# Two-layer block on one core: the queries' output product in rounded parts, with work moved between engines

## The edit

Four things. The output product becomes three products of rounded parts (high x high, high x low, low x high), for which VectorE makes the low part of each turned tile and of each combined matrix. VectorE no longer adds the output row: ScalarE copies it out of the accumulator and GpSimd adds the row. The scaling of the sums goes from VectorE to ScalarE. And ln2_b times its gate is added to x by GpSimd in the stage of the keys; x is then written to DRAM group by group and read back in the networks, since the low parts take its place in SBUF.

```diff
 # keys: SyncE and GpSimd
+                    sp.wait_ge(x_shifted, n + 1)
+                    sp.dma_start(f.x_dram[n], g.x[:, n * G:(n + 1) * G, :].rearrange("p j d -> p (j d)")).then_inc(x_kept, 16)
...
+                    pool.tensor_tensor(x, x, ln2_b[:, n // 2:n // 2 + 1, :].to_broadcast([P, G, D]), ALU.add).then_inc(x_shifted, 1)
...
                     add_features(n)
+                    if n + 1 < NG:
+                        shift_x(n + 1)
 # queries: GpSimd
-                for n in range(NG):
-                    pool.wait_ge(normed, n + 4)
-                    x = g.x[:, n * G:(n + 1) * G, :]
-                    pool.tensor_tensor(x, x, mod[:, n // 2:n // 2 + 1, SA, :].to_broadcast([P, G, D]), ALU.add)
...
+                for i in range(NT):
+                    pool.wait_ge(out_copied, i + 1)
+                    if i % G == 0:
+                        pool.wait_ge(h_in[i // G % HQ], 16 * (i // G // HQ + 1))
+                    row = hq[:, i // G % HQ, i % G, :]
+                    pool.tensor_tensor(row, q_out[:, i % 2, :], row, ALU.add).then_inc(finished, 1)
 # queries: VectorE
-                def finish(i):
-                    dve.wait_ge(out_done, i + 1)
...
-                    dve.tensor_tensor(row, out_ps[:, i % 2, 0:D], row, ALU.add).then_inc(finished, 1)
+                def cross_low(i):
+                    dve.wait_ge(crossed_out, i + 1)
+                    if i >= 2:
+                        dve.wait_ge(out_done, i - 1)
+                    dve.tensor_tensor(qnT_lo[:, i % 2], turn_ps[:], qnT[:, i % 2].bitcast(F32), ALU.subtract).then_inc(crossed_low, 1)
+
+                def combined_low(b):
+                    for half in range(2):
...
+                        dve.wait_ge(kv_out_ready, 2 * b + half + 1)
+                        dve.tensor_tensor(kv_out_lo[b % 2][:, chunks, :], slot(...), kv_out(b)[:, chunks, :].bitcast(F32), ALU.subtract).then_inc(kv_low, 1)
...
                     if 0 <= s + 1 < NT:
                         normalise(s + 1)
+                    for b in range(B):
+                        if kv_step(b) == s - 1:
+                            combined_low(b)
                     if i < NT:
                         diag(i)
-                    if 0 <= s - 2 < NT:
-                        finish(s - 2)
+                    if 0 <= s < NT:
+                        cross_low(s)
                     if i < NT:
                         shift(i)
 # queries: ScalarE
+                def scale_sums(b):
+                    for k in range(KD):
+                        part = f.sums[:, b, k, :]
+                        act.activation(part, part, ACT.Identity, scale=alpha[:, b:b + 1], bias=eps_sum[:, b, k:k + 1]).then_inc(scaled, 1)
+
+                def copy_out(i):
+                    act.wait_ge(out_done, i + 1)
+                    if i >= 2:
+                        act.wait_ge(finished, i - 1)
+                    act.activation(q_out[:, i % 2, :], out_ps[:, i % 2, 0:D], ACT.Copy).then_inc(out_copied, 1)
 # queries: TensorE
                     for c in range(CH):
-                        last = pe.matmul(out_ps[:, i % 2, 0:D], qnT[:, i % 2, c, :], kv_out(i // TB)[:, c, :], start=(c == 0), stop=(c == CH - 1))
+                        pe.matmul(into, qnT[:, i % 2, c, :], high[:, c, :], start=(c == 0), stop=False)
+                        pe.matmul(into, qnT[:, i % 2, c, :], low[:, c, :], start=False, stop=False)
+                        last = pe.matmul(into, qnT_lo[:, i % 2, c, :], high[:, c, :], start=False, stop=(c == CH - 1))
 # networks: SyncE and VectorE
+                for n in range(NG):
+                    sp.dma_start(g.x[:, n * G:(n + 1) * G, :].rearrange("p j d -> p (j d)"), f.x_dram[n]).then_inc(x_in[n], 16)
...
                 def finish(n):
                     dve.wait_ge(out_rstd, n + 1)
+                    dve.wait_ge(x_in[n], 16)
```

More of the change, by code:

```diff
@@ L1432 @@
 SUMS_AT, WV_AT = 77056, 212704
+X_AT, WIDE_AT = 16512, 158976
 ROWS_AT_STEP, WEIGHTS_AT_STEP = NT - 5, NT - 5
 TURN_AT_STEP = NT - 2
+ROWS_BACK = 6
 Q_AHEAD = 2
@@ L1489, in performer_keys @@
         first_sum = t.sb("k_first_sum", [P, G, KD])
+        ln2_b = t.sb("k_ln2_b", [P, B, D])
         next_raw = [dash[:, NG % 2, KD * i:KD * (i + 1), :] for i in range(2)]
@@ L1506, in performer_keys @@
         own, next_in = mk.sem("k_dve"), mk.sem("qw_in")
+        ln2_in, ln2_gated, x_shifted, x_kept = mk.sem("k_ln2_in"), mk.sem("k_ln2_gated"), mk.sem("k_x_shifted"), mk.sem("k_x_kept")
         hT_out, next_hT_in = [mk.sem("k_hT_out0"), mk.sem("k_hT_out1")], mk.sem("q_first_hT_in")
@@ L1540, in _ @@
                 load(1)
+                for b in range(B):
+                    sp.dma_start(ln2_b[:, b, :], a["L1_attn_ln2_b"].partition_broadcast(P)).then_inc(ln2_in, 16)
                 for n in range(NG):
@@ L1561, in _ @@
                 sp.wait_ge(next_hT_in, 32)
+                sp.wait_ge(x_kept, 16 * NG)
             @block.gpsimd
@@ L1599, in add_features, with shift_x @@
                         pool.tensor_tensor(k_all[:], k_all[:], e[:, j, :], ALU.add).then_inc(added if j < tiles - 1 else all_ready, 1)
+                def shift_x(n):
+                    if n:
+                        pool.wait_ge(h_ready, n)
+                    else:
+                        pool.wait_ge(tile_h, G)
+                        pool.wait_ge(ln2_gated, 1)
+                    x = g.x[:, n * G:(n + 1) * G, :]
+                    pool.tensor_tensor(x, x, ln2_b[:, n // 2:n // 2 + 1, :].to_broadcast([P, G, D]), ALU.add).then_inc(x_shifted, 1)
                 for j in range(G):
@@ L1604, in _ @@
                 power(1)
+                pool.wait_ge(ln2_in, 16 * B)
+                pool.tensor_tensor(ln2_b[:], ln2_b[:], mod[:, :, GA, :], ALU.mult).then_inc(ln2_gated, 1)
+                shift_x(0)
                 for n in range(NG):
@@ L1958, in performer_queries @@
         e, prod, squares = f.wide[:, 0, 0:3, :], f.wide[:, 0, 3, :], f.wide[:, 1, 3, :]
-        qnT = f.wide[:, 1, 0:2, :].rearrange("p i (c n) -> p i c n", c=CH)
+        qnT = nc.alloc_sbuf_tensor_at("qnT_hi", [P, 2, CH, P], F32R, offset=WIDE_AT + SLAB // 2 * G)
         kv = f.wide[:, 1, 2, :].rearrange("p (c n) -> p c n", c=CH)
@@ L1966, in performer_queries @@
         slot = lambda u: ring[:, u % 2, :]
-        kv_out = lambda b: f.sums[:, b].rearrange("p k n -> p (k n)").rearrange("p (c d) -> p c d", c=CH)
-        kv_in, ln2_in, ln2_gated = mk.sem("kv_in"), mk.sem("ln2_in"), mk.sem("ln2_gated")
+        at = lambda name, shape, offset, dt: nc.alloc_sbuf_tensor_at(name, shape, dt, offset=X_AT + offset)
+        kv_out_hi = [nc.alloc_sbuf_tensor_at(f"kv_out_hi{b}", [P, CH, D], F32R, offset=SUMS_AT + b * SLAB) for b in range(B)]
+        kv_out = lambda b: kv_out_hi[b]
+        kv_out_lo = [at(f"kv_out_lo{i}", [P, CH, D], i * SLAB, F32R) for i in range(2)]
+        qnT_lo, q_out = at("qnT_lo", [P, 2, CH, P], 2 * SLAB, F32R), at("q_out", [P, 2, D], 3 * SLAB, F32)
+        kv_in, ln2_in, out_copied = mk.sem("kv_in"), mk.sem("ln2_in"), mk.sem("q_out_copied")
+        crossed_low, kv_low = mk.sem("qnT_low"), mk.sem("kv_out_low")
         h_in, y_out = [mk.sem(f"q_h_in{i}") for i in range(HQ)], f.y_out
@@ L1978, in performer_queries @@
             mk.sem("kv_out_done"), mk.sem("kv_out_ready"))
-        own, gate_in = mk.sem("q_dve"), mk.sem("gate_in")
+        own, gate_in, eps_ready = mk.sem("q_dve"), mk.sem("gate_in"), mk.sem("q_eps_ready")
         nf = f.early
@@ L1985, in performer_queries @@
                                                                mk.sem("q_net_high"), mk.sem("q_net_low"))
-        freed = {"query": squared, "dash": shifted, "kv": kv_ready, "out": kv_out_ready}
+        freed = {"query": squared, "dash": shifted, "kv": kv_ready, "out": kv_low}
         by_head = lambda ap: ap.rearrange("p (h m) -> p h m", h=H)
@@ L2008, in _ @@
                 for b in range(B):
-                    sp.dma_start(mod[:, b, SA, :], a["L1_attn_ln2_b"].partition_broadcast(P)).then_inc(ln2_in, 16)
-                for b in range(B):
                     sp.dma_start(mod[:, b, CA, :], a["L1_attn_ln2_g"].partition_broadcast(P)).then_inc(ln2_in, 16)
@@ L2028, in _ @@
             def _(pool):
[L2029 to L2033, removed]
-                for n in range(NG):
-                    pool.wait_ge(normed, n + 4)
-                    x = g.x[:, n * G:(n + 1) * G, :]
-                    pool.tensor_tensor(x, x, mod[:, n // 2:n // 2 + 1, SA, :].to_broadcast([P, G, D]), ALU.add)
-                for i in range(2):
-                    pool.wait_ge(rows_var, i + 1)
-                    rsqrt_rows(pool, nf.rstd, nf.var, g.minus_half, G, rows_rstd)
+                pool.wait_ge(ln2_in, 16 * B)
+                pool.tensor_tensor(mod[:, :, CA, :], mod[:, :, GA, :], mod[:, :, CA, :], ALU.mult)
+                for i in range(NT):
[4 more added lines that the diff above has]
```

(53 more changed lines are left out.)

## What the kernel has to compute

```python
q, k, v = (einsum('bnd,dhk->bnhk', x, W) for W in (Wq, Wk, Wv))      # 16 heads of 64
qf, kf = feats(q, proj, True), feats(k, proj, False)                  # exp(dash - diag - max) + 1e-6
kv = einsum('bnhm,bnhd->bhmd', kf, v)
attn = einsum('bnhm,bhmd->bnhd', qf, kv) / einsum('bnhm,bhm->bnh', qf, sum(kf, axis=1))[..., None]
out1 = layernorm(x + einsum('bnhd,hdo->bno', attn, Wo), ln1_g, ln1_b)
enc  = layernorm(out1 + elu(out1 @ W1 + b1) @ W2 + b2, ln2_g, ln2_b)
...
x = x + ga * enc        # here ln2_b times ga is added to x ahead of time
x = x + gb * ffn(layernorm(x) * (1 + cb) + sb)
```

## The kernel as it stood

| what | value |
|---|---|
| median of 3 runs | 1596.75 us (1593.96 to 1601.59) |
| profiled execution, its own time | 1591.25 us |
| its span | 1589.3 us |
| busy share: PE, DVE, ACT, POOL | 92%, 72%, 43%, 34% |
| busy in 870 to 1180 us (queries): PE, DVE, ACT, POOL | 310.00, 248.68, 103.59, 25.27 us of 310.00 |
| mean granted TensorE clock there | 1.00 |

### Its profile

How to read it: one execution, slowest core, us unless ns; L and a number is a source line. 1 busy time by engine, 2 the same in 40 slices (tenths; PEclk the granted TensorE clock), 3 DMA queues, 4 the chain that set the end, 5 groups by cost and what they waited for, 6 DMA issues and landing times. The chain is left out here.

```text
span 1589.3 us, 23492 instructions
## 1 busy us (share of the span) xinstructions
PE 1464.6 (92%) x8615; PEld 1206.2 (76%) x8615; DVE 1145.7 (72%) x2279; ACT 688.2 (43%) x1288; POOL 542.4 (34%) x529
## 2 busy tenths in 40 slices
PE   8878569999994799999998999999998999989997
PEld 6445458999993666666646888888887989979996
DVE  6577795774104788788747878787876888999995
ACT  1135125555553222222223233333347777767774
POOL 2412035555652222222310220000005555547666
PEclk7888679999997999999999999999999999999999
DMA  6537829999973211111114011111212000000001
GB/s 212 221 129 243 279 64 268 273 292 276 288 197 95 106 67 66 67 66 67 67 53 160 27 54 54 53 54 54 67 38 102 15 27 14 1 1 27 28 14 40
DMA packets 125617, 167.86 MB, mean 106 GB/s; under 512 B 13840, under 2 KB 89656, under 8 KB 124480
## 3 DMA queue, kind: packets, MB, share of 16 engines
q1 hardware_dynamic: 111712, 144.89, 27.0%
q0 software_dynamic: 9216, 12.59, 4.4%
q10 hardware_dynamic: 4576, 8.90, 1.6%
HBM read 124.36 MB, written 41.99 MB: 105 GB/s over the span
## 5 line engine op out<-in xcount | busy, mean ns | idle before, releaser
L2540 POOL TENSOR_TENSOR ff_hid_lo<-ff_hid,ff_hid_hi 128x512 fp32r<-128x512 f32 x128 | 174.0, 1363 | 158.8 <-ACT ff_hid_hi L2455 157.5
L1327 PE MATMUL h_ps<-xT,w 128*128 128x128 f32 x1536 | 203.6, 287 | 1.1 <-ACT xT L967 1.1
L1327 PEld LDWEIGHTS h_ps<-xT,w 128*128 128x128 f32 x1536 | 190.6, 199 | 9.6 <-issue 9.6
L2792 PE MATMUL ff_down<-ff_w_hi,ff_hid_hi 128*128 128x256 f32 x512 | 146.6, 286 | 7.0 <-POOL ff_hid_lo L2540 4.5
L2793 PE MATMUL ff_down<-ff_w_lo,ff_hid_hi 128*128 128x256 f32 x512 | 145.1, 283 | 0.0
L2794 PE MATMUL ff_down<-ff_w_hi,ff_hid_lo 128*128 128x256 f32 x512 | 145.1, 283 | 0.0
L1440 PE MATMUL k_ring<-w_hi,hT_hi 128*128 128x512 f32 x256 | 118.8, 464 | 9.8 <-DVE hT_lo L1666 3.7
L1882 PE MATMUL k_acc<-wide_rows,hk 128*128 128x512 f32 x256 | 119.4, 599 | 2.5 <-ACT wide_rows L1816 2.5
L1158 DVE TENSOR_TENSOR yT<-yT_ps,b2T 128x256 f32<-128x256 f32 x48 | 20.4, 425 | 132.4 <-PE yT_ps L1341 130.9
L2239 PE MATMUL q_out_ps<-kv_sums,wide_rows 128*128 128x256 f32 x512 | 115.5, 379 | 0.0
L1807 ACT ACTIVATE k_squares<-k_ring 128x1024 f32<-128x1024 f32 x32 | 32.8, 1025 | 180.8 <-PE k_ring L1442 180.8
(11 more groups left out here) (463 smaller groups left out, 3482.8 us busy)
## 6 DMA issues: line engine op xcount, KB each, us to landing
w<-in_L_ffn_W_dram SPq DMA_DIRECT2D x48, 1024.0 KB, 6.0
w<-in_L_ffn_W_dram SPq DMA_DIRECT2D x48, 256.0 KB, 8.2
expert_sum_dram<-f_zero SPq DMA_DIRECT2D x8, 1024.0 KB, 15.1
x<-in_L_attn_x_dram SPq DMA_DIRECT2D x4, 1024.0 KB, 11.1
h_dram<-hg SPq DMA_DIRECT2D x8, 512.0 KB, 4.0
h_dram<-hk SPq DMA_DIRECT2D x8, 512.0 KB, 6.0
hT_dram<-hT_hi SPq DMA_DIRECT2D x8, 512.0 KB, 6.6
hT_dram<-hT_lo SPq DMA_DIRECT2D x8, 512.0 KB, 7.4
```

The lines of the kernel that those rows point to most:

```text
L1327: last = pe.matmul(h_ps[:, e % 2, s * KD + c, :], w1[:, ring_slot(e % RING), s, k, c::KD], xT[:, e % 2, k, :], start=(k == 0), stop=(k == ...
L2540: pool.tensor_tensor(hid_lo[:, m % PARTS, :], hid[:, m % WHOLES, :], hid_hi[:, m % PARTS, :].bitcast(F32), ALU.subtract).then_inc(part_low, 1)
L2792: pe.matmul(into, hid_hi[:, m % PARTS, tile], high[:, c, :], start=(c == 0 and j % 2 == 0), stop=False)
```

## A guess before measuring

TensorE was taken to bound the queries before the change and VectorE after it. Terms of +6, +2, -1 and +1 us sum to +8 us, giving 1604 us, range 1592 to 1615 us.

## Measured

Slower: a run takes 1.6% more time than it did.

| what | before | after |
|---|---|---|
| median | 1596.38 us (1593.96 to 1601.59) | 1622.87 us (1618.41 to 1625.81) |
| ratio to before, 95% interval | | 1.0161 (1.0134 to 1.0187) |
| profiled execution, its span | 1589.3 us | 1620.9 us |
| busy share: PE, DVE, ACT, POOL | 92%, 72%, 43%, 34% | 90%, 74%, 43%, 35% |

The kernel became slower by 1.6%, some 26 us. The two profiled executions lie 31.6 us apart, and that can be divided by landmarks that both have: VectorE's first operation on the scores of each tile (`k_row_peak` in the keys, `q_top` in the queries) and TensorE's last output product.

The account below looks back on a forecast made before the run.

Parts of the forecast that it names:

- The step of the queries becomes VectorE's, 10.0 us in place of 9.80 us: Queries: without the row add (0.33 us) and with a low part (1.13 us), VectorE's loop becomes about 10.0 us, bounding the step.
- TensorE's step falls to about 9.2 us: Queries: 24 products of rounded parts take 2.8 us a tile, against 3.4 us for sixteen passes, so TensorE's step falls.
- +0.2 us on some 27 tiles, +6 us: Queries: the cost of VectorE bounding the step in place of TensorE, 0.2 us on each of some 27 tiles.
- this loop of 9.2 us: Queries: VectorE's closed loop before the change, about 9.2 us without the 0.49 us wait for TensorE and the gap around it.
- In the keys GpSimd's shift and the store fit in idle time.: Keys: GpSimd's shift of x and the store of x were claimed to fit in idle time; no cost was put.
- In the combining steps the low part of the matrix must be made before a ring slot comes free, but VectorE loses two scalings; estimated net -1 us.: Combining steps: low part needed before a ring slot comes free, against two scalings fewer on VectorE; net -1 us.
- The last steps +2 us: Queries: the last three steps, with the networks' statistics, where VectorE has no slack already, cost about 2 us more.
- the end +1 us: End of the queries: copy and add on two engines and one more link before the last products add 1 us.
- the way back of x a microsecond or so: Reading x back: it returns before it is used, with a stall of a microsecond or so possible.
- The rival, that TensorE's saving counts in full (near 1582 us).: Queries: VectorE's low part finds room; TensorE saves 0.5 us on 32 tiles; faster by over 0.5% had chance 0.15.

## Afterwards

### Why the prediction was wrong

The kernel took 1622.87 us where 1604 us had been forecast, with a range to 1615 us. The direction was right and the size was not. The main cause of the slower time is that VectorE's chain of work became longer in three places, by more than TensorE's cheaper products gave back. In the steps of the queries VectorE makes the low part of each turned tile: with that alone left out, and TensorE's number of products kept, the kernel took 1597.76 us, 1.0016 of before in place of 1.0161, which is 23 us less. Once for each of the four batches it also makes the low part of the combined matrix, while TensorE waits: with these alone left out it took 1605.72 us, 1.0073 of before, 14 us less. In the keys GpSimd's adds hold VectorE's operations: with the adds alone left out it took 1610.64 us, 1.0090 of before, 11 us less (the product that feeds the adds went with them). Together that is more than the 26 us lost, because TensorE's saving shows once such work is gone.

What the prediction missed lies above all in two of these places. In the profiled executions the keys grew by 10.8 us, where it had put nothing, and the opening of the queries and the three later steps in which TensorE combines a batch's matrices grew by 7.5 us, where it had put a gain of 1 us.

- **The step of the queries becomes VectorE's, 10.0 us in place of 9.80 us.** Right. It measured 10.01 us, the wait of 0.49 us for TensorE vanished, and with the low part of the tile left out it was 9.16 us with the same number of products.
- **TensorE's step falls to about 9.2 us.** Right, 9.16 us.
- **+0.2 us on some 27 tiles, +6 us.** A little small, and put together otherwise. The plain steps of 9.80 us were 17, and cost 4.1 us. In four steps after the opening the kernel before did not run at 9.80 us but at 8.90 to 9.22 us: VectorE was behind and caught up at the length of its own loop. At 10.01 us each those steps lost 0.8 to 1.1 us. With the next step, in which the sums of the following batch are scaled, these five cost 3.2 us (46.85 to 50.06 us). The prediction had this loop of 9.2 us in hand and used it only against 9.80 us.
- **"In the keys GpSimd's shift and the store fit in idle time."** This is the step that failed most: the keys grew by 10.8 us. GpSimd did have the time. But its add of 2.44 us was put right behind its sums of features, where VectorE scales the rows of the next group, and the four operations went from 3.5 to as much as 6.25 us. With six of the eight adds placed beside a reduction of VectorE the kernel took 1612.83 us, 1.0107 of before and 9 us less, with the row operations at 3.54 us; with the stores of x moved behind the stage's last loads they stayed at 5.6 to 6.25 us and the kernel at 1620.34 us. The Trainium skill states a mechanism for it ("SBUF — State Buffer", section "Who interferes with whom"): VectorE and GpSimd share a pair of SBUF ports that one instruction holds to its end, and a `tensor_scalar` in a two-port mode needs it, as does an operation with two SBUF inputs beside a GpSimd operation that reads SBUF, while a `tensor_reduce` doesn't. The traces agree on who is held: the `tensor_scalar` of 128x256 took 0.40 us at its fastest and up to 2.53 us beside a GpSimd operation of 2.4 us; a `scalar_tensor_tensor` with two SBUF inputs took 3.35 us in place of 1.23 us in the opening of the queries, beside a GpSimd product of 2.35 us; the reduction kept its 1.22 us. In which mode this `tensor_scalar` ran no trace shows.
- **The rest of the keys' loss.** The gap before the all-reduce's result went from 5.9 us to between 7.5 and 8.4 us in five of the groups. It was back at about 5.9 us in both kernels where the row operations were back, with the store of x in place, and still at 7.5 to 8.3 us with the stores moved away. So it follows from VectorE's delay and not from the store. That it then meets the group's loads, issued from 590.6 us on, 1 us after the peak in place of 3 us, is only inferred. With the adds left out the keys were still 2.1 us longer than before, all of it in their first group, and that stays open.
- **"In the combining steps the low part of the matrix must be made before a ring slot comes free, but VectorE loses two scalings; estimated net -1 us."** Wrong in sign. The scalings that VectorE lost gave back 0.6 us in two later steps; the three combining steps cost 2.3 us more in sum and the opening 5.2 us. The prediction named the slot and gave TensorE's wait for it no price. But the slot is freed by the low part, 2.35 us of work behind VectorE's normalising, and TensorE's next projection (which waits 2.60 us), ScalarE's squares and then VectorE again (which waits 4.68 us, 4.37 us before) hang on it, so the work is not hidden in that wait. Without these low parts the three combining steps took 12.91 us each in place of 17.37, 15.77 and 17.36 us, less even than the 15.5 to 16.3 us of before. In the opening 2.1 us more come from GpSimd's product for ln2_g, which met VectorE's operation with two SBUF inputs there; the prediction had no such term.
- **The last steps +2 us, the end +1 us, the way back of x a microsecond or so.** The first two are near: the last two steps of the queries grew by 1.3 us, the stretch to the last product by 1.8 us. For the way back no cost is shown. The networks grew by 2.1 us in the profiled execution (402.7 to 404.8 us), but with the same program there they took 401.8 to 403.6 us in the kernels with the stores moved, with the adds moved or left out, and with the matrices' low parts left out. In the two without the tile's low part they took 407 us, which stays open.
- **The rival, that TensorE's saving counts in full (near 1582 us).** It did not come true for this kernel: VectorE's low part found no room. That there is a saving to be had is shown, as without the adds in the keys and the low part of the tile the kernel took 1587.44 us, 0.4% less than before (0.9958, 0.9940 to 0.9976). The arithmetic of the rival, 0.5 us on 32 tiles, gives 16 us and so nearer 1581 us.

### What to carry to other kernels

Before work is moved to an engine because it is idle, look at what the bounding engine runs in that very stretch: GpSimd's add of 2.4 us did not lengthen a VectorE reduction and lengthened four scalings of rows in SBUF by 2.1 to 2.7 us. Where two engines' loops are within 10% of each other, as 9.2 and 9.8 us here, price each step by the longer of the two new loops, and look for the steps that ran at the shorter one before. And if a ring slot is freed by an operation moved to a later place in another engine's program, count the whole chain up to its release, not the operation.

### What the runs showed of the hardware

A product of rounded parts with 256 columns starts every 0.12 us, so three of them (0.36 us) replaced a plain float32 product of the same shape, two passes at about 0.22 us each. The price of that is not on TensorE but the low parts, 1.22 us of VectorE for each 128x1024. An operation of VectorE can take six times its length (0.40 to 2.53 us) without a wait being shown before it: the time beside GpSimd stands as busy time in the profile. It is seen by comparing the shortest and the longest of one group, not by the list of waits. In the keys VectorE's operation just ahead of the scalings reads its scores from PSUM; it kept its 1.22 us beside the same sums of GpSimd.
